# Attention scores by four heads at once, and the last batch's routing weights spread on TensorE

## The diff under test

Scores: `attn_quad` replaces two `attn_pair` steps on PE. It runs the sixteen matmuls of four heads in four row groups, each head in a bank of its own. Two of the four banks are the old score banks, the other two are the hidden-value banks (first two batches) or the second hidden-value bank and the bank of the attention context, `attn_ps` (later batches). So the first quad of a batch waits until the batch before has read its attention output (`s_z`), and the first context step waits for three exponentials in place of two.

Last batch's routing: `W` is written four times side by side (`W4`), turned by two 128x128 transposes, copied once by ACT, and multiplied by a one-hot matrix with 32 rows (`last_spread`, eight matmuls in four row groups) into four banks. ACT takes the relu of the last batch's hidden values into `WB`; DVE multiplies the two. The transfer to DRAM and back is gone for this batch alone. The `ORDER` of every engine is written anew, with more `warm` steps.

```diff
-        "attn_pair0": (40, 55, 83, 106, 132, 155, 171, 195),
-        "attn_pair3": (51, 62, 94, 117, 143, 167, 185, 211),
-        "attn_combine": (61, 82, 112, 134, 161, 182, 207, 223),
-        "moe_select": (92, 122, 150, 178, 200, 220, 236, 252),
-        "moe_pair0": (93, 142, 180, 197, 219, 244, 255, 262),
-        "moe_spread": (101, 131, 166, 187, 210, 229, 242, 256),
-        "moe_pair3": (130, 157, 191, 213, 230, 253, 260, 272),
-        "moe_output": (136, 172, 196, 216, 240, 254, 261, 273),
-        "warm": (2, 3, 4, 6, 7, 9, 10, 11, 13, 23, 24, 25, 26, 27, 28, 32, 33, 34, 35, 36, 38, 39, 43, 46, 47, 68, 69, 70, 71, 72, 78, 79, 87, 96, 98, 99, 100, 231, 232, 233, 235, 237, 238, 248, 249, 251, 257, 263, 264, 265, 266, 267, 268, 269),
...
+        "attn_combine": (80, 102, 125, 147, 171, 192, 217, 238),
+        "moe_select": (116, 140, 161, 191, 211, 229, 248, 267),
+        "moe_pair0": (133, 167, 197, 215, 233, 250, 260),
+        "moe_spread": (128, 148, 182, 207, 225, 239, 254),
+        "moe_pair3": (158, 187, 208, 230, 249, 259, 270),
+        "moe_output": (170, 200, 218, 236, 252, 261, 275),
+        "attn_quad0": (49, 74, 106, 130, 153, 175, 198, 220),
+        "attn_quad1": (61, 82, 109, 134, 156, 179, 202, 222),
+        "last_keys": (272, 274, 276, 278),
+        "last_turn": (271,),
+        "last_spread": (273,),
+        "last_out": (277, 279, 280, 281),
+        "warm": (2, 3, 4, 5, 6, 7, 8, 9, 10, 12, 13, 15, 16, 17, 18, 20, 21, 24, 25, 28, 29, 32, 33, 34, 35, 36, 37, 45, 46, 47, 48, 50, 51, 54, 55, 56, 57, 58, 59, 63, 64, 65, 66, 67, 72, 77, 78, 79, 88, 89, 90, 91, 93, 94, 95, 99, 100, 104, 105, 112, 115, 118, 119, 124, 185, 193, 243, 244, 246, 247, 262, 263, 265, 269),
...
+        W4 = sb("W4", [P, TB, P // E, E])
+        WT4 = sb("WT4", [P, N])
+        onehot = sb("onehot", [P, 2, P])
...
-        attn_ps = ps("attn_ps")
         both_ps = es.enter_context(nc.psum_tensor("sc_ps", [P, 4 * N], F32))
         sc_ps = [both_ps[:, 0:2 * N], both_ps[:, 2 * N:4 * N]]
         ffn_ps = ps("ffn_ps")
-        spare_ps = es.enter_context(nc.psum_tensor("hidden_ps", [P, 4 * N], F32))
-        hidden_ps = [spare_ps[:, 0:2 * N], spare_ps[:, 2 * N:4 * N]]
+        rest_ps = es.enter_context(nc.psum_tensor("rest_ps", [P, 6 * N], F32))
+        hidden_ps = [rest_ps[:, 0:2 * N], rest_ps[:, 2 * N:4 * N]]
+        attn_ps = rest_ps[:, 4 * N:6 * N]
         moe_ps = ps("moe_ps")
 
         def conv_bank(b):
@@ -417,15 +429,13 @@
 
         DOUBLE = 2
 
-        def spare(b, p):
-            return b < DOUBLE and p % 2 == 1
-
         def score_bank(b, p):
-            return spare_ps if spare(b, p) else both_ps
-
-        def exps_before(b, p):
-            n = H // 2 * b + p
-            return next((m + 1 for m in range(n - 1, -1, -1) if spare(m // 4, m % 4) == spare(b, p)), 0)
+            if p in (0, 3):
+                return both_ps[:, :]
+            return rest_ps[:, 0:4 * N] if b < DOUBLE else rest_ps[:, 2 * N:6 * N]
+
+        def last_bank(q):
+            return (conv_ps[:, :], both_ps[:, 0:2 * N], both_ps[:, 2 * N:4 * N], attn_ps[:, :])[q]
...
+            def done_before(step, b, name):
+                order = ORDER["tensor"]
+                return sum(p < order[name][b] for p in order[step])
+
+            def attn_quad(b, g):
 
                 pe.wait_ge(s_HLT, b + 1)
-                if exps_before(b, p):
-                    pe.wait_ge(s_prob, exps_before(b, p))
+                if b or g:
+                    pe.wait_ge(s_prob, H // 2 * b + 2 * g)
+                if b >= DOUBLE and g == 0:
+                    pe.wait_ge(s_z, b)
+                    spread = done_before("moe_spread", b, "attn_quad0")
+                    if spread:
+                        pe.wait_ge(s_wT, spread)
                 for t in range(TB):
                     for side in range(2):
-                        for i in range(2):
-                            h = 2 * p + i
-                            j = slice(32 * (h % 4), 32 * (h % 4) + 32)
-                            last = mm(score_bank(b, p)[:, (2 * i + t) * N:(2 * i + t + 1) * N], HLT[j, 0, h // 4, t * P:(t + 1) * P],
-                                      HLT[j, side, h // 4, :], start=(side == 0), stop=(side == 1))
-                            if t == TB - 1 and side == 1:
-                                last.then_inc(s_score_ps, 1)
+                        for j in range(4):
+                            rows = slice(32 * j, 32 * j + 32)
+                            i = 2 * (j % 2) + t
+                            last = mm(score_bank(b, 2 * g + j // 2)[:, i * N:(i + 1) * N], HLT[rows, 0, g, t * P:(t + 1) * P],
+                                      HLT[rows, side, g, :], start=(side == 0), stop=(side == 1))
+                last.then_inc(s_score_ps, 1)
 
             def attn_context(b, g):
-                pe.wait_ge(s_prob, H // 2 * b + 2 * g + 2)
+                pe.wait_ge(s_prob, H // 2 * b + (2 if g == 0 and b < DOUBLE else 4 if g else 3))
...
+                pe.wait_ge(s_prob, 2 * (done_before("attn_quad0", b, "moe_spread") + done_before("attn_quad1", b, "moe_spread")))
...
+            def last_keys(q):
+                if q == 0:
+                    pe.wait_ge(s_xtT, NB)
+                    pe.wait_ge(s_hw, EB // 2 * (NB - 1))
+                else:
+                    pe.wait_ge(s_relu, q)
+                for i in range(2):
+                    k = 2 * q + i
+                    last = mm(hidden_ps[0][:, i * N:(i + 1) * N], keys_sb[:, k * EPB:(k + 1) * EPB, :].rearrange("p e h -> p (e h)"),
+                              XTT[:, (NB - 1) % 4, :], start=True, stop=True)
+                last.then_inc(s_keys_ps, 1)
+
+            def last_turn(b):
+                pe.wait_ge(s_w, NB)
+                pe.wait_ge(s_wT, NB - 1)
+                pe.wait_ge(s_prob, H // 2 * NB)
+                for t in range(TB):
+                    last = tr(hidden_ps[1][:, t * P:(t + 1) * P], W4[:, t].rearrange("p r e -> p (r e)"), ident[:, :])
+                last.then_inc(s_wT_ps, 1)
+
+            def last_spread(b):
+                pe.wait_ge(s_onehot, 4)
+                pe.wait_ge(s_wT, NB)
+                pe.wait_ge(s_t0, NB)
+                pe.wait_ge(s_z, NB)
+                for i in range(2):
+                    for q in range(4):
+                        rows = slice(32 * q, 32 * q + 32)
+                        last = mm(last_bank(q)[:, i * N:(i + 1) * N], onehot[rows, i], WT4[rows, :], start=True, stop=True)
+                last.then_inc(s_wide_ps, 1)
+
+            def last_out(q):
+                moe_out(NB - 1, q)
+
             def moe_out(b, q):
-
+                if q == 0 and b:
+                    pe.wait_ge(s_out_sb, b)
                 pe.wait_ge(s_hw, EB // 2 * b + q + 1)
...
-                act.wait_ge(s_score_ps, H * b + 2 * p + 2)
+                act.wait_ge(s_score_ps, 2 * b + p // 2 + 1)
                 if b >= 1:
                     act.wait_ge(s_ctx_ps, 2 * (b - 1) + p // 2 + 1)
-                fn(EB_[:, 2 * p:2 * p + 2, :, :].rearrange("p h t n -> p (h t n)"), score_bank(b, p)[:, :], ACT.Exp,
+                fn(EB_[:, 2 * p:2 * p + 2, :, :].rearrange("p h t n -> p (h t n)"), score_bank(b, p), ACT.Exp,
                    scale=1.0 / math.sqrt(DK)).then_inc(s_prob, 1)
...
+            def last_keys(q):
+                act.wait_ge(s_keys_ps, EB // 2 * (NB - 1) + q + 1)
+                if q == 0:
+                    act.wait_ge(s_hw, EB // 2 * (NB - 2))
+                fn(WB[:, (NB - 1) % 2, 2 * q:2 * q + 2, :].rearrange("p i n -> p (i n)"), hidden_ps[0][:, :], ACT.Relu).then_inc(s_relu, 1)
+
+            def last_onehot(b):
+                act.wait_ge(s_ident, 6)
+                for q in range(4):
+                    rows = slice(32 * q, 32 * q + 32)
+                    for i in range(2):
+                        at = 32 * q + 2 * q + i
+                        last = copy(onehot[rows, i].rearrange("p (e h) -> p e h", e=EPB),
+                                    ident[rows, at:at + EB * (EPB - 1) + 1:EB][:, :, None].to_broadcast([32, EPB, HE]))
+                    last.then_inc(s_onehot, 1)
+
+            def last_turn(b):
+                act.wait_ge(s_wT_ps, NB)
+                copy(WT4[:, :], hidden_ps[1][:, 0:N]).then_inc(s_wT, 1)
...
-                V.scalar_tensor_tensor(out=W[:, b], in0=SR[:, b, :, 0:E], scalar=0.0, in1=SG[:, b, :, 0:E],
-                                       op0=ALU.is_equal, op1=ALU.mult).then_inc(s_w, 1)
+                if b < NB - 1:
+                    V.scalar_tensor_tensor(out=W[:, b], in0=SR[:, b, :, 0:E], scalar=0.0, in1=SG[:, b, :, 0:E],
+                                           op0=ALU.is_equal, op1=ALU.mult).then_inc(s_w, 1)
+                else:
+                    four = [P, P // E, E]
+                    for t in range(TB):
+                        last = V.scalar_tensor_tensor(out=W4[:, t], in0=SR[:, b, t, None, 0:E].to_broadcast(four), scalar=0.0,
```

(151 more changed lines are left out.)

## What the kernel has to compute

```python
# Layer 1, per batch: convolution-style attention
s = f(x) @ g(x).T;  o = gamma * softmax(s) @ h(x) @ Wv + bv + x
# Layer 2: 8 heads of 16, the same projection for query, key and value
proj = quantum(h)                               # cos, then running products
scores = einsum('bhsd,bhtd->bhst', proj, proj) / sqrt(16)
ctx = einsum('bhst,bhtd->bhsd', softmax(scores), proj)
x1 = layernorm(x + ctx @ W_comb.T + b_comb)
out = layernorm(x1 + relu(cos(x1[..., :8]) * cos(phi) @ W1.T + b1) @ W2.T + b2)
# Layer 3: 32 experts of 32 hidden, top 2 of 32 by sigmoid
sel = sigmoid(xt @ expert_sel.T)
w = zeros((T, 32)).at[arange(T)[:, None], top2_idx].add(top2_val)
h = relu(einsum('td,edh->teh', xt, keys))
out = einsum('teh,te,ehv->tv', h, w, values)
```

## The kernel as it stood

| | |
|---|---|
| time, median of 3 | 196.96 us (196.68 to 197.0) |
| span of the profiled execution | 194.7 us |
| PE busy | 180.4 us (93%) |
| DVE, ACT, POOL busy | 128.0, 109.9, 91.9 us |
| chain that ended last | PE 48%, POOL 17%, DVE 15%, ACT 7%, issue 7%, DMA 4% |

### Its profile

One profiled execution on the slowest core, in us unless ns is written; L12 is line 12 of the kernel. 1 busy time (PEld: TensorE's weight loads), 2 busy tenths in 40 slices (PEclk: granted clock), 3 DMA queues, 4 the chain that ended last, 5 costly groups with the idle time before them and its releaser, 6 DMA issues.

```text
span 194.7 us, 4211 instructions
## 1 busy us (share of the span) xinstructions
PE 180.4 (93%) x1402; PEld 127.0 (65%) x1402; DVE 128.0 (66%) x451; ACT 109.9 (56%) x224; POOL 91.9 (47%) x237
## 2 busy tenths in 40 slices
PE   7989789998989999999999999999999969999994
PEld 3556455656665768776776677858867937677672
DVE  0267878576886789688965879686385764763332
ACT  2146798986997884777288798736925223010000
POOL 4665686855386265855651563452442450110000
PEclk9999999999999999999999999999999999999999
DMA  6990000000002600053001440720190074803800
GB/s 153 335 350 6 3 2 2 3 2 3 0 0 79 146 2 0 3 141 84 2 2 37 127 91 10 169 47 3 61 215 32 4 178 103 189 0 96 185 2 27
DMA packets 7174, 14.08 MB, mean 72 GB/s; under 512 B 1120, under 2 KB 5616, under 8 KB 6128
## 3 DMA queue, kind: packets, MB, share of 16 engines
q1 hardware_dynamic: 6848, 13.65, 27.1%
q10 hardware_dynamic: 304, 0.16, 0.3%
HBM read 12.49 MB, written 1.31 MB: 71 GB/s over the span
## 4 chain that ended last, share of the span: by engine, by line
PE 48%; POOL 17%; DVE 15%; ACT 7%; issue 7%; DMA 4%; SPq 1%; POOLq 0%; DVEq 0%; ACTq 0%
PE hidden_ps L725 9%; PE moe_ps L708 8%; PE attn_ps L625 5%; PE sc_ps L611 4%; PE ffn_ps L676 4%; POOL rstd L1171 4%; DMA WB<-w_dram 3%; PE conv_ps L580 2%; PE hidden_ps L493 2%; PE attn_ps L633 1%; POOL YB L1230 1%; PE attn_ps L648 1%; POOL var L1169 1%; DVE HWT L1119 1%; ACT L788 1%
## 5 line engine op out<-in xcount | busy, mean ns | idle before, releaser
L725 PE MATMUL hidden_ps<-XTT,keys_sb 128*128 128x256 f32 x128 | 34.2, 389 | 0.7 <-DVE HWT L1119 0.7
L708 PE MATMUL moe_ps<-HWT,val_sb 128*128 128x256 f32 x128 | 33.3, 384 | 0.0
L1119 DVE SCALAR_TENSOR_TENSOR HWT<-hidden_ps,WB 128x512 f32<-128x512 f32 x32 | 21.9, 685 | 16.1 <-PE hidden_ps L725 13.7
L808 ACT ACTIVATE EB_<-sc_ps 128x1024 f32<-128x1024 f32 x28 | 28.7, 1026 | 5.6 <-PE sc_ps L611 5.4
L708 PEld LDWEIGHTS moe_ps<-HWT,val_sb 128*128 128x128 f32 x128 | 23.7, 190 | 4.7 <-DVE HWT L1119 1.0
L725 PEld LDWEIGHTS hidden_ps<-XTT,keys_sb 128*128 128x128 f32 x128 | 22.1, 190 | 5.5 <-DVE HWT L1119 3.0
L1169 POOL TENSOR_SCALAR var<-mv 128x2 f32<-128x2 f32 x24 | 5.4, 226 | 31.4 <-DVE mv L894 30.5
L611 PE MATMUL sc_ps<-HLT 32*128 32x256 f16 x224 | 17.1, 270 | 1.2 <-ACT EB_ L808 0.7
L1171 POOL TENSOR_TENSOR rstd<-var,minushalf 128x2 f32<-128x2 f32 x24 | 16.8, 700 | 2.0
L625 PE MATMUL attn_ps<-EB_,PA 128*32 128x256 f32 x256 | 16.5, 384 | 0.0
L676 PE MATMUL ffn_ps<-w2T_sb,HID 128*128 128x128 f32 x128 | 16.1, 279 | 0.0
(11 more groups left out here) (178 smaller groups left out, 367.7 us busy)
## 6 DMA issues: line engine op xcount, KB each, us to landing
WB<-w_dram SPq DMA_DIRECT2D x32, 256.0 KB, 4.5
XT<-in_xT SPq DMA_DIRECT2D x8, 128.0 KB, 5.0
out<-OB SPq DMA_DIRECT2D x8, 128.0 KB, 1.9
X<-in_x SPq DMA_DIRECT2D x7, 128.0 KB, 5.0
keys_raw<-in_keys SPq DMA_DIRECT2D x1, 512.0 KB, 5.8
val_sb<-in_values SPq DMA_DIRECT2D x1, 512.0 KB, 6.6
pb_sb<-in_pb SPq DMA_DIRECT2D x1, 464.0 KB, 5.0
w2T_sb<-in_w2T SPq DMA_DIRECT2D x1, 256.0 KB, 4.9
```

The costliest lines, as they stand in the source:

```text
L708: last = mm(moe_ps[:, 0:N], val_sb[:, k, :], HWT[:, k % 4, :], start=(k == 0), stop=(k == EB - 1), skip_group_check=True)
L725: last = mm(hidden_ps[0][:, i * N:(i + 1) * N], keys_sb[:, k * EPB:(k + 1) * EPB, :].rearrange("p e h -> p (e h)"), XTT[:, b % 4, :], star ...
L808: fn(EB_[:, 2 * p:2 * p + 2, :, :].rearrange("p h t n -> p (h t n)"), score_bank(b, p)[:, :], ACT.Exp, scale=1.0 / math.sqrt(DK)).then_inc ...
L1119: V.scalar_tensor_tensor(out=HWT[:, half, :].rearrange("p i n -> p (i n)"), in0=hidden_ps[0][:, :], scalar=0.0, in1=WB[:, b % 2, 2 * q:2 * ...
```

## A guess before measuring

PE was taken to bound the middle, and the last batch's routing weights on their way through DRAM the end. 196.96 - 3.5 (scores) - 8.3 (tail) gave about 185.2 us, range 179 to 192 us.

## On the chip

Faster: a run takes 2.9% less time than it did.

The kernel after takes 190.77 us (190.31 to 191.15), the kernel before 196.82 us beside it: a ratio of 0.9713, 95% interval 0.9664 to 0.9762, faster by 2.9%, some 5.7 us (the two medians are 6.05 us apart). The span of the profiled execution fell by the same, from 194.7 to 189.0 us. 11.8 us had been forecast.

What follows compares the result with a forecast made beforehand.

Steps and rivals of the forecast that it cites:

- The scores: Score matmuls mid-kernel: four row groups overlap, a quad takes about 0.6 us in place of 1.2, 3.5 us counted as gain.
- The tail: Last batch's routing weights: without the DRAM trip, the end comes about 8.3 us earlier, counted from the end of the turn.
- The rival of the forecast: First quad waits for attn_ps: six batches each lose 3.2 us, kernel about 204 us; slower by over 0.2% given 0.08.

## Afterwards

### Why the prediction was half right

**The main cause.** PE's work sets the end, and the gain of 5.7 us is mostly PE time taken out of the scores, which counts once the last batch's weights no longer travel through DRAM. A quad, the sixteen score matmuls of four heads side by side, took PE's score work from 19.49 to 9.88 us of busy time. With 7.0 us of it put back (each quad issued twice) the kernel took 195.19 us in place of 190.77, so 4.4 us of the gain went. What is left, 1.4 us by the medians (ratio 0.9954, with an interval that just reaches 1), is about what the new route of the last batch's weights was worth by itself in the old kernel (195.1 us against 196.59).

**The scores: right.** The forecast counted on four row groups at once, about 0.6 us for a quad and 3.5 us at the end. A quad took 0.59 us, and with 7.0 of the 9.6 us of score work put back the kernel took 4.4 us more. The 3.5 us were counted by judgement, not from rows; that they came this near is in part luck. The Trainium skill's page "TensorEngine Tiling (Array Packing)", section "Key Properties", says that tiles of the array work independently and in parallel; the trace agrees, with sixteen matmuls in 0.59 us where eight took 0.54.

**The tail: the step that failed.** The forecast held that the end waits for the last batch's weights on their way through DRAM, and took 8.3 us off for that trip (the terms of this figure are not written out), counted from the end of the turn (PE's transposes of these weights). Its sum adds this to the scores' 3.5 us, as if the turn itself came earlier by those. From the turn on, the kernel did become 7.5 us shorter (17.86 to 10.39 us), but the turn came 1.8 us later. Before, for 16.62 of the 17.86 us PE was busy, and only 2.05 us of that were warm matmuls. While the weights travelled PE worked on batch 6's expert pairs; three steps of hidden values and three of outputs, 6 x 0.86 = 5.2 us, are what the new order moves. With the transfer gone this work is still there. It now stands ahead of the turn; left behind the turn, as in the run with the new route alone, PE is busy for 15.99 of 16.67 us. So with the score work of before the term was worth 1.5 us (195.1 us against 196.59), not 8.3. The forecast did name PE's work as what the tail cannot shed, and then took batch 6's pairs as done by a turn that came no later. The measured 190.77 us lies inside its range of 179 to 192 us all the same, near the slow end; that is the range's width and not the tail's term.

**Why the turn came later although the scores had shrunk.** The stretches ahead of the turn answer it: first all of PE, then the warm matmuls, then the hidden values and the values of the expert layer; before (with the warm matmuls behind the turn in a line of their own), then after.

```profile
0.00:174.68 174.68, 163.81 (x1333) 115.38 (x1333) 121.58 (x441) 109.58 (x223) 91.90 (x237) 1.00 0.28 72
0.00:174.68 174.68, 16.47 (x52) 5.16 (x52) 1.00 0.28 72
174.68:195.00 20.32, 2.05 (x8) 0.78 (x8) 1.00 0.30 74
0.00:174.68 174.68, 26.34 (x100) 17.17 (x100) 1.00 0.28 72
0.00:174.68 174.68, 25.03 (x96) 17.75 (x96) 1.00 0.28 72
```

```profile
0.00:176.47 176.47, 165.84 (x1375) 118.36 (x1385) 124.80 (x446) 119.19 (x237) 91.48 (x237) 1.00 0.27 72
0.00:176.47 176.47, 21.83 (x71) 7.97 (x80) 1.00 0.27 72
0.00:176.47 176.47, 30.03 (x112) 19.07 (x112) 1.00 0.27 72
0.00:176.47 176.47, 27.61 (x108) 20.07 (x108) 1.00 0.27 72
```

By busy time PE did 6.3 us more of expert work ahead of the turn (26.34 and 25.03 to 30.03 and 27.61), 5.4 us more of warm matmuls (16.47 to 21.83) and 9.6 us less of scores. That leaves 2.0 us more, just what all of PE was busy for longer (163.81 to 165.84), while it stood for about as long as before (10.9 and 10.6 us). The turn came 1.8 us later. So more than half of what the scores gave back ahead of the turn stands there again as warm matmuls.

**The parts need each other.** With the weights of the last batch sent through DRAM again and all else of the change in place, PE's clock kept up by warm matmuls, the kernel took 197.97 us, 1.4 us more than before the change and 7.2 us more than the kernel after. The work that had hidden the transfer had gone ahead of the turn, and PE filled 7.50 us with warm matmuls. So the route is worth 1.5 us in the old order and 7.2 in the new one, and what it is worth in one order cannot be added to what the scores are worth in the other. The new route alone took 1.5 us off, all the rest alone put 1.4 us on; together they took 5.7 off.

**The rival of the forecast**, that waiting for the attention output would cost each batch 3.2 us and bring 204 us, did not come. In the kernel after, PE's waits ahead of quads were 1.2 us on exponentials and 0.2 us on a copy in all; other steps filled the time.

**Left open.** The old order with quads and the new route was not tried: the quads' banks include that of the attention output, so the first quad of a batch has to stand behind the combine of the batch before, and the old order does not. That the new order by itself is worth little is only inferred, from the two runs with about the old score work and the new route, 195.1 us in the old order and 195.19 in the new. Nor was it separated how much of the 4.4 us is PE's own time and how much the exponentials that wait for longer quads.

### What to carry to other kernels

Before taking a transfer's latency off the end, list what the busiest engine does while it is in flight; only the time in which that engine idles or does throw-away work is to be had, and the rest moves. Here that was 1.2 + 2.1 us, of which the new matmuls took 1.1 back; 1.5 were measured. A shorter stretch behind a milestone is no gain until it is known where the milestone itself goes. To price work on an engine, issue it twice: it keeps every wait and order and shows how much of it reaches the end, here two thirds. It also makes those wait longer who need the result, so the price is of both.

### What the runs showed of the hardware

Matmuls in different row groups did not keep the program's order. With each quad written as two halves, eight matmuls of row groups 2 and 3 behind eight of groups 0 and 1, the second half started 0.03 us after the first, ahead of six matmuls that the program has before it, and all sixteen took 0.59 us. The pairs of the kernel before were issued apart, with other steps or waits on the same two banks between them; that this is what kept them from overlapping was not tested. The Trainium skill's page "TensorE: Matmul & The Clock Gate", section "Part 3: Packing small matmuls — row/col tiling", describes a reorder window from which weight loads of a non-conflicting row group are pulled ahead; the trace agrees as far as the 0.03 us go. The same section of the Trainium skill's page says that matmuls themselves start in program order; this trace shows otherwise.

In the kernel after with the last batch's weights sent through DRAM again, PE stood for 6.69 us, and the next expert pair took 3.57 us where one at full clock took 1.91. The granted clock of these 3.57 us was 0.50, the lower of the two levels (1.2 in place of 2.4 GHz); from 192.86 us on, with PE at work without a gap, it was 1.00 again. With 34 warm matmuls in the wait in place of 7 the kernel took 197.97 us in place of 199.85, some 1.9 us less.
